# Transformer block with two attentions: where the context's values are projected

**Profiler page.** The page is one execution under the profiler, slowest core; times in us unless marked ns, Lnnn a source line. Parts: engine busy times, 40 slices in busy tenths (PEclk is TensorE's granted clock), DMA queues, the critical chain, the costliest instruction groups (busy, mean ns, idle before and its releaser), DMA issues.

```text
span 265.0 us, 6571 instructions; the slowest of 8 cores (259.3 to 265.0 us)
## 1 busy us (share of the span) xinstructions
PE 231.8 (87%) x1895; PEld 170.6 (64%) x1895; DVE 173.7 (66%) x329; ACT 161.5 (61%) x310; POOL 88.6 (33%) x103
## 2 busy tenths in 40 slices
PE   0096999899999989999989999996998799999995
PEld 0084876655555656556656556653476799999994
DVE  6876367888788896888896888899400568431212
ACT  8365323898788486778687778698635446313221
POOL 7545800033041055211045922047000429523322
PEclk9999999799999999999999999999559999999999
DMA  6998942200110303240003247323400000010001
GB/s 154 249 360 296 340 152 60 60 17 13 38 51 1 102 22 124 54 139 3 2 24 110 65 107 258 102 52 119 148 16 2 0 2 0 2 51 1 2 1 49
DMA packets 12697, 22.21 MB, mean 84 GB/s; under 512 B 3656, under 2 KB 7192, under 8 KB 12664
## 3 DMA queue, kind: packets, MB, share of 16 engines
q1 hardware_dynamic: 11848, 19.57, 24.0%
q0 software_dynamic: 816, 2.23, 2.5%
HBM read 12.08 MB, written 1.74 MB: 52 GB/s over the span
## 4 chain that ended last, share of the span: by engine, by line
PE 72%; issue 8%; DVE 8%; ACT 7%; DMA 3%; ACTq 0%; DVEq 0%; POOL 0%; SPq 0%; POOLq 0%
PE ps L319 26%; PE ps L595 13%; PE ps L563 11%; PE ps L576 8%; PE ps L750 6%; DVE nm L1007 4%; ACT pr L826 3%; DMA craw<-ctx_t 3%; PE ps L608 3%; PE ps L519 1%; PE ps L512 1%; ACT onraw L844 1%; DVE h L987 1%; PE ps L624 1%; PE ps L534 1%
## 5 line engine op out<-in xcount | busy, mean ns | idle before, releaser
L1007 DVE TENSOR_REDUCE nm<-ps 128x1 f32<-128x512 f32 x160 | 101.4, 683 | 20.2 <-PE ps L563 19.6
L826 ACT ACTIVATE pr<-ps 128x512 f32<-128x512 f32 x160 | 86.2, 601 | 16.6 <-PE ps L576 14.1
L576 PE MATMUL ps<-qs,ks 64*128 64x256 f32 x320 | 66.5, 322 | 4.3 <-ACT pr L826 4.0
L563 PE MATMUL ps<-ks,qs 63*128 63x512 f32 x160 | 60.9, 455 | 0.6 <-DVE nm L1007 0.2
L576 PEld LDWEIGHTS ps<-qs,ks 64*128 64x128 f32 x320 | 45.9, 196 | 11.8 <-issue 11.1
L595 PE MATMUL ps<-pr,v 128*17 128x256 f32 x640 | 44.7, 400 | 0.0
L563 PEld LDWEIGHTS ps<-ks,qs 63*128 63x128 f32 x160 | 27.8, 189 | 20.5 <-issue 19.6
L319 PE MATMUL ps<-h,wah 128*128 128x256 f32 x200 | 38.2, 286 | 0.0
L319 PEld LDWEIGHTS ps<-h,wah 128*128 128x128 f32 x200 | 31.2, 193 | 1.2 <-issue 1.1
L924 ACT ACTIVATE gate<-ps,small_sb 128x256 f32<-128x256 f32 x20 | 9.4, 473 | 28.5 <-PE ps L319 28.5
L319 PE MATMUL ps<-h,wal 128*128 128x256 f32 x120 | 25.7, 284 | 0.0
(11 more groups left out here) (126 smaller groups left out, 342.6 us busy)
## 6 DMA issues: line engine op xcount, KB each, us to landing
war<-wa SPq DMA_DIRECT2D x6, 640.0 KB, 5.1
wbr<-wb SPq DMA_DIRECT2D x2, 800.0 KB, 4.8
outs<-onraw SPq DMA_DIRECT2D x8, 128.0 KB, 2.1
qs<-sq POOLq DMA_DIRECT2D x8, 128.0 KB, 2.3
wqk1r<-wqk SPq DMA_DIRECT2D x3, 320.0 KB, 10.8
qs<-sq SPq DMA_DIRECT2D x7, 128.0 KB, 2.4
ks<-sq_v SPq DMA_DIRECT2D x3, 256.0 KB, 4.4
ks<-sq_pr SPq DMA_DIRECT2D x3, 256.0 KB, 2.9
```

The source lines that it names most:

```text
L563: nc.tensor.matmul(ps[:, turn_bank("smax", i, qt), :], qs[rows_of(h, STACK), h // 2, toks], keys_of(p)[0][rows_of(h, STACK), h // 2, :], s ...
L576: ins = nc.tensor.matmul(ps[:, scores_bank(i, pair), (kt % 2) * HALF:(kt % 2) * HALF + HALF], keys_of(p)[0][rows_of(h, ROWS), h // 2, kt * ...
L826: nc.scalar.activation(pr_pairs[pair][:, i % ring, :, :].rearrange("p k n -> p (k n)"), ps[:, scores_bank(i, pair), :], ACT.Exp, scale=SCA ...
L1007: nc.vector.tensor_reduce(nm[:, G % 2, qt, row:row + 1], ps[:, turn_bank("smax", i, qt), :], AX_X, ALU.max, negate=True).then_inc(smax_use ...
```

**Starting point.**

| what | value |
|---|---|
| time, median of 3 executions | 268.62 us (268.07 to 269.07) |
| profiled execution: its own time | 266.71 us |
| profiled execution: span of the slowest core (core 6) | 265.0 us |
| TensorE matmul (PE) busy | 231.8 us, 87% |
| TensorE weight load (PEld) busy | 170.6 us, 64% |
| VectorE (DVE) busy | 173.7 us, 66% |
| ScalarE (ACT) busy | 161.5 us, 61% |
| GpSimd (POOL) busy | 88.6 us, 33% |
| chain that ended last | PE 72%, issue 8%, DVE 8%, ACT 7%, DMA 3% |
| TensorE's score maxima, line 563 | 160 matmuls, 60.9 us busy |
| VectorE's reductions of them, line 1007 | 160, 101.4 us busy |

**Task.**

```python
h1 = _ln(x, n1_g, n1_b)
x = _attn(h1, h1, q1, k1, v1, o1_w, o1_b, heads) + x
h2 = _ln(x, n2_g, n2_b)
x = _attn(h2, context, q2, k2, v2, o2_w, o2_b, heads) + x
h3 = _ln(x, n3_g, n3_b)
proj = h3 @ ff_w1 + ff_b1
a, g = jnp.split(proj, 2, axis=-1)
ff = a * jax.nn.gelu(g, approximate=False) @ ff_w2 + ff_b2
return ff + x

def _attn(x, ctx, wq, wk, wv, wo, bo, heads):
    q, k, v = x @ wq, ctx @ wk, ctx @ wv      # each split into heads
    sim = einsum('bhid,bhjd->bhij', q, k) * dh ** -0.5
    out = einsum('bhij,bhjd->bhid', softmax(sim), v)
    return out @ wo + bo
```

**Patch.** The four context value tiles leave the opening. They become turns of the ring in the first phase, at the second pair of heads 6, 8, 10 and 12 (`VALUES_AT` counts pairs: 13, 17, 21, 25), on TensorE and ScalarE alike. The four tiles of x's values stand one before each of the first four heads' maxima, and in other PSUM banks. The last projection of the first attention, `qkC` (heads 16 to 19), moves from the second place of the opening's maxima to behind the fifth head. The weights of the context's values are kept in another place of SBUF, since they live longer. On VectorE one more of three weight subtractions is made (before, GpSimd had two of them), and the subtraction for `k2A` comes after the split of the normalized features.

```diff
--- before.py
+++ after.py
@@ -82,6 +82,7 @@
 
 PV_AT = {0: (10, 10, 14, 14), 1: (10, 10, 14, 14), 2: (10, 10, 14, 14), 3: (10, 10, 13, 13), 4: (9, 9, 11, 11)}
 MAXIMA_AT = 0
+VALUES_AT = (13, 17, 21, 25)
 
 
 def pv_at(g):
@@ -164,7 +165,7 @@
     wah, wal = ff_lo
     war = ff_raw[1]
 
-    starts = [("wv1", [P, DC, D]), ("wk2", [P, CC, 3 * P]), ("wv2", [P, CC, D])]
+    starts = [("wv1", [P, DC, D]), ("wk2", [P, CC, 3 * P])]
     start_lo, start_raw, (pr,) = place(
         [(n + "h", s, F32R) for n, s in starts] + [(n + "l", s, F32R) for n, s in starts]
         + [("whole_start", [P, 2, N], F32), ("sq_pr", [P, 2, N], F32R)],
@@ -174,8 +175,8 @@
     pr_pairs = [pr[:, 0:2 * RINGS[0], :].rearrange("p (h k) n -> p h k n", k=2),
                 pr[:, 2 * RINGS[0]:2 * sum(RINGS), :].rearrange("p (h k) n -> p h k n", k=2)]
     sq_pr, whole_start = start_lo.pop(), start_lo.pop()
-    wv1h, wk2h, wv2h, wv1l, wk2l, wv2l = start_lo
-    wv1r, wk2r, wv2r = start_raw[3:6]
+    wv1h, wk2h, wv1l, wk2l = start_lo
+    wv1r, wk2r = start_raw[2:4]
 
     (c1, c2, craw), (ot, rsb, onh, onl, tok_pair, tok_last, onraw) = place(
         [("c1", [P, CC, N], F32R), ("c2", [P, N], F32R), ("craw", [P, CC, N], F32)],
@@ -184,10 +185,12 @@
          ("onraw", [P, NG - STORED, HALF], F32)],
     )
 
-    (wbl, wbh, gate, u), (wbr,), (_, qs) = place(
+    (wbl, wbh, gate, u), (wbr,), (_, wv2r), (wv2h, wv2l, _, qs) = place(
         [("wbl", [P, MC, D], F32R), ("wbh", [P, MC, D], F32R), ("gate", [P, 2, HALF], F32), ("u", [P, 4, HALF], F32)],
         [("wbr", [P, MC, D], F32)],
-        [("wb_first", [P, MC, D], F32), ("qs", [P, H // 2, N], F32R)],
+        [("wv2h_", [P, CC, D], F32R), ("wv2r", [P, CC, D], F32)],
+        [("wv2h", [P, CC, D], F32R), ("wv2l", [P, CC, D], F32R), ("wb_rest", [P, MC - 2 * CC, D], F32),
+         ("qs", [P, H // 2, N], F32R)],
     )
     (u1, u2), (ks2,) = place([("u1", [P, MC, HALF], F32R), ("u2", [P, MC, HALF], F32R)],
                              [("ks2", [P, H // 2, N], F32R)])
@@ -382,6 +385,7 @@
             turns += smax_at(i, pair)
             if pair == MAXIMA_AT and maxima_group(i):
                 turns.append(("maxima", maxima_group(i)))
+            turns += [("value", t) for t in range(NT) if 2 * i + pair == VALUES_AT[t]]
             for q, at in ways(i, pair):
                 turns += [("turn", NG * q + g) for g in range(STORED, NG) if at == PE_AT[f"turn {g}"] and q < 3]
                 turns += [("by feature", q, c) for c in (1, 2) if at == PE_AT[f"by feature {c}"] and q < 3]
@@ -401,6 +405,8 @@
             return smax_used, 2 * k + rest[0] + 1
         if kind == "maxima":
             return mt_evac, k + 1
+        if kind == "value":
+            return v_evac, NT + k + 1
         if kind == "turn":
             return tok_scaled, scaled_value(k)
         if kind == "by feature":
@@ -416,9 +422,7 @@
     def turn_wait(*turn):
 
         n = turn_of[turn] - len(TURN_BANKS)
-        if n >= 0:
-            return turn_done(n)
-        return (v_evac, 1) if turn_bank(*turn) == DB else None
+        return turn_done(n) if n >= 0 else None
 
     def last_turn_in_db():
 
@@ -475,7 +479,7 @@
         return xn[:, T % HT, :] if e else xn_start[:, T, :]
 
     def values_bank(a, t):
-        return ((DB, OB, 0, 1), (2, OB, 0, 1))[a][t]
+        return turn_bank("value", t) if a else (OB, 2, 0, 1)[t]
 
     def wqk_part(engine, c):
         return engine.tensor_tensor(wqk1l[:, c, :], wqk1r[:, c, :], wqk1h[:, c, :], ALU.subtract)
@@ -653,24 +657,21 @@
         tile("kA", None)
         f["qB"] = tile("qB", f["k2A"])
         f["kB"] = tile("kB", f["t0"])
-        f["v0"] = values(0, 0, f["k2B"])
-        f["qkC"] = tile("qkC", f["t1"])
+        values(0, 0, f["t2"])
         smax(0, 0), smax(0, 1)
-        f["v1"] = values(0, 1, f["t2"])
+        values(0, 1, f["t1"])
         smax(1, 0), smax(1, 1)
-        f["v2"] = values(0, 2, f["qB"])
+        values(0, 2, f["qB"])
         smax(2, 0), smax(2, 1)
-        f["v3"] = values(0, 3, f["kB"])
+        values(0, 3, f["kB"])
         smax(3, 0), smax(3, 1)
-        f["w0"] = values(1, 0, f["qkC"])
-        f["w1"] = values(1, 1, f["v1"])
         maxima(0)
         smax(4, 0), smax(4, 1)
-        f["w2"] = values(1, 2, f["v2"])
+        tile("qkC", (v_evac, 2))
         smax(5, 0), smax(5, 1)
-        f["w3"] = values(1, 3, f["v3"])
         smax(6, 0), smax(6, 1)
-        pe.wait_ge(v_evac, 2 * NT)
+        pe.wait_ge(v_evac, NT)
+        pe.wait_ge(sq_lo, TILES.index("qkC") + 1)
 
         def pair_of(r, f, sides=(1, 0)):
 
@@ -727,6 +728,9 @@
                             outputs(G, kt)
                 if pair == MAXIMA_AT and maxima_group(i):
                     maxima(maxima_group(i))
+                if 2 * i + pair in VALUES_AT:
+                    t = VALUES_AT.index(2 * i + pair)
+                    values(1, t, turn_wait("value", t))
                 for q, at in ways(i, pair):
                     next_half(q, at)
                 if (i, pair) in FF_FIRST_AT:
@@ -878,15 +882,10 @@
         tile("kA")
         tile("qB")
         tile("kB")
-        values(0, 0)
+        for t in range(NT):
+            values(0, t)
+        maxima(0)
         tile("qkC")
-        for t in range(1, NT):
-            values(0, t)
-        values(1, 0)
-        values(1, 1)
-        maxima(0)
-        values(1, 2)
-        values(1, 3)
 
         def next_half(q, at):
             for c in (0, 1, 2):
@@ -908,6 +907,8 @@
                         outputs(G)
                 if pair == MAXIMA_AT and maxima_group(i):
                     maxima(maxima_group(i))
+                if 2 * i + pair in VALUES_AT:
+                    values(1, VALUES_AT.index(2 * i + pair))
                 for q, at in ways(i, pair):
                     next_half(q, at)
             if i in WEIGHTS_AT:
@@ -1061,20 +1062,22 @@
             normalize(0, T)
         dve.wait_ge(wqk_hi, 1)
         wqk_part(nc.vector, 0).then_inc(wqk_lo[0], 1)
-        tile("k2A")
+        dve.wait_ge(wqk_hi, 2)
+        wqk_part(nc.vector, 1).then_inc(wqk_lo[1], 1)
         for c in range(DC):
             feature_hi(0, c)
             feature_lo(0, c)
+        tile("k2A")
         tile("k2B")
         tile("k2C")
         tile("qA")
         tile("kA")
         tile("qB")
         tile("kB")
-        smax(0, 0), smax(0, 1)
-        tile("qkC")
-        for i in range(1, AHEAD):
+        for i in range(AHEAD):
             smax(i, 0), smax(i, 1)
+            if i == FIRST_MAXIMA_AT + 1:
+                tile("qkC")
         dve.wait_ge(stacked["kA"][1], 16 * 3)
         nc.vector.memset(v2[:, :, :, DH:DH + 1], 1.0).then_inc(consts_made, 1)
 
@@ -1232,9 +1235,8 @@
         nc.gpsimd.memset(ks1[:, :, :].bitcast(F32), 1.0).then_inc(ones_made[0], 1)
         norm(0)
         normalize(0)
-        for c in range(1, DC):
-            pool.wait_ge(wqk_hi, c + 1)
-            wqk_part(nc.gpsimd, c).then_inc(wqk_lo[1], 1)
+        pool.wait_ge(wqk_hi, DC)
+        wqk_part(nc.gpsimd, DC - 1).then_inc(wqk_lo[1], 1)
         weight_lo(0)
         weight_lo(1)
         pool.wait_ge(ones_made[0], 1)
```

**Forecast.** It took TensorE, with VectorE's reductions behind it, to bound the opening, and TensorE heads 6 to 12: 268.6 - 1.4 + 3.0 = 270.2 us, put at 269.9 for a little more absorption, range 267.3 to 271.5.

**After the run.** Change in run time: +3.5%.

The changed kernel takes 278.3 us (median of 7 executions, 276.92 to 278.81); the kernel before, beside it on the same chip, takes 268.62 us. The ratio is 1.035, with a 95% interval of 1.032 to 1.038: slower by 9.7 us. In some executions the cores of one die ran slower than those of the other, as in one of the kernel before at 287.87 us; the medians count these executions, the ratios don't, and where a profile shows it the text names the cores that it reads. The profiled execution is now that of core 5, with a span of 275.2 us.

The account below looks back on a forecast made before the run.

Parts of the forecast that it names:

- Step one: Opening, to the second maxima: context tiles gone and last projection late give 0.6 us, a shorter first cast 0.8; sum -1.4 us.
- Its fourth head at 37.2 us: Opening: predicted start of the fourth head's matmul, from which reductions end at 39.1 and second maxima come at about 47.5 us.
- Step two: Opening: moving a weight subtraction from GpSimd to VectorE shortens the first cast, which took 1.43 us; given 0.8 us.
- Step three: Heads 6 to 12: the context tiles' 3.7 us fall on busy TensorE, some 0.7 us idle absorbs them: +3.0 us.
- its 0.7 us of idle time: Heads 6 to 12, about 12 us: TensorE's idle time that can absorb part of the context tiles' 3.7 us.
- The way to the other side: Tiles fill TensorE's waits, costing 1.2 us; opening's reductions close up, giving back 3.2: 266.6 us; faster by over 0.5%: 0.19.

**Why the prediction was wrong.**

The forecast was 269.9 us, in a range of 267.3 to 271.5; the kernel takes 278.3 us, against 268.6 before. The main cause is the place of the last projection, behind the fifth head. With the projection alone put back, the kernel took 270.6 us: 7.7 of the 9.7 us. In the order of VectorE and GpSimd of before, the late place cost 5.4 to 5.8 us (274.75 against 268.92 us). It costs in two ways, by the order of the work and by TensorE's clock, and the clock is the larger part of the whole loss. With nearly every pause of TensorE in the opening filled by matmuls whose result nobody uses, and the order of all else kept, the kernel took 272.0 us: about 6 us (6.3 by the medians, 5.7 by the ratios) are clock, which the prediction didn't have at all. These parts overlap and do not add up to the loss, as the late place also brings part of the low clock.

- Step one said that the opening gets 1.4 us shorter, 0.6 by the order of the work and 0.8 by a shorter cast, with the second group's maxima at 46.7 us. This is the step that failed. They came at 56.05 us, 7.9 us later than before (48.16).
  - It took for granted that the first head's maxima start as soon as TensorE gets to them. They start when the copies of queries and keys have landed, at 31.9 to 33.3 us over the cores, no earlier than before (31.5 to 34.3). The projection, 1.75 us of TensorE's work, had stood in just that wait. Moved away, it left a pause of 2.6 to 3.3 us, and was still to be done later. With VectorE's and GpSimd's order of before the pause was 1.2 to 1.6 us, so the rest of it comes from the new order.
  - It costed everything at full clock. From 34 to 51 us the granted clock was 0.52, so a value tile of x and its head took 3.6 us in place of 2.0 and the projection 3.71 us in place of 1.75. On that core the first maxima came 12.0 us behind the first head's matmul, in place of 8.1 on cores at full clock, and the second ones 10.8 us behind the first, in place of 8.4. The late projection stood ahead of the sixth head's maxima on TensorE and of their reductions on VectorE, which stood 3.65 us for it.
  - Its count of the order itself was close. From the first to the second maxima it had 8.4 us (39.1 to 47.5); on the cores where the clock stayed up for most of the way between them, the run with only the first pause filled and the one with VectorE's order put back show 8.4 us. With the projection early and the context tiles gone these are 6.0 us, so the late place costs 2.5 us even at full clock. The prediction had the 8.4 us, against 6.8 in the kernel before, but counted them from a start that was 2.1 us too early: it put the first maxima at 39.1 us, and with the first head's matmul where it was, at 33.1 us, and the maxima 8.1 us behind it, they come at 41.2. (Its fourth head at 37.2 us is 0.2 early by its own numbers: 39.17 less 1.75 is 37.4.)
  - It saw that TensorE would wait for VectorE ahead of the first maxima, where two context tiles had filled the gap, but priced that wait without the clock. With the context tiles alone moved the wait was 1.3 us, and behind it the clock fell on all eight cores.
- Step two said that the shorter cast brings 0.8 us. The cast fell from 1.43 to 0.72 us and the projections began 0.8 us earlier in the median of the cores, but the copies set the start of what follows. The same reorder puts the first key tile's subtraction behind the feature splits, so that tile's last copy is issued at 21.93 us in a queue in which the queries' copies stand after it. With the order put back the kernel took 274.75 us: the reorder costs 3.6 us by the medians (2.7 by the ratios) and gains nothing. With it the queries' copies took 4.2 to 4.8 us to land, with the order put back 3.1 to 3.6. That the queue's order is what makes them late is argued from the chain of waits, which holds ten issues in a row from 21.93 to 27.69 us. The 1.5 MB of weight loads in front of the copies don't do it (276.7 us with them moved behind, and the pause as long on six of eight cores).
- Step three said that the four context tiles cost 3.0 us in heads 6 to 12. The direction was right and the size too large: the two groups grew by 1.0 and 0.9 us, 1.9 of the tiles' 3.7 us. Nearly half went into waits of TensorE for ScalarE: in the chain of waits of these two groups ScalarE had 2.0 us before and has none now, where the tiles have 3.7. The busy share of 7.59 of 8.00 us, from which the prediction took its 0.7 us of idle time, hides such waits, as the matmuls of the profile overlap. Moved alone, the tiles make the kernel 1.3 us slower by the ratio (1.0049, interval 1.0011 to 1.0088).
- The way to the other side, reductions that close up and give back 3.2 us, was there in small: with the context tiles alone moved, seven reductions ran without a gap and gave back 1.0 us.

In these runs the low clock comes behind pauses of TensorE, and it makes what follows longer, though not every pause brings it. The trace of the kernel before had a case of it, and it was passed over: TensorE idle from 46.9 to 48.2 us, then a granted clock of 0.53 from 48.0 to 51.5. It had cost little there: from the second to the third maxima that core took 5.82 us, against 5.33 on the three cores whose clock did not fall. The Trainium skill (TensorE: Matmul & The Clock Gate, "Part 1: The HAM clock gate") says that an idle TensorE is gated to 1.2 GHz and that activity lets it go again. The first half agrees with the traces, where the clock fell behind waits of TensorE. The second does not show in the profile's busy time: from 34 to 51 us TensorE was busy for 15.88 of 17.00 us and the granted clock was 0.52. The same page's section "HAM oscillation — how this bites in real kernels" warns of waits for DMA that make the burst behind them start cold; the pause of 3.07 us for a copy, followed by 1.2 GHz from about 35 us, is such a case.

What stays open: why the clock stays down for 16 us under that load, and how much of the 6.3 us belongs to each pause. Filling the first one alone gave 277.5 us, 0.8 less and not clear of the noise, but on seven of the eight cores part of it was left, and the slowest core sets the time. No run tells a single pause from a stretch that is sparse as a whole, since the filling of all pauses removed both.

**What to carry to other kernels.**

Before work is moved out of a stretch, ask what its engine would stand waiting for there: a piece of work that fills a wait is free where it is and needs new room anywhere else. A pause of TensorE can cost more than its own length; here pauses of 1.3 to 3.3 us were followed by half the clock. Look at the granted clock behind every pause of the kernel before, and price the work behind a new pause at both clocks. In a program that runs in order, work that is needed late (here for heads 16 to 19) should not stand ahead of work that another engine is waiting for.

**What the runs showed of the hardware.**

- The clock differs from core to core in one execution of one program. In the profiled execution of the changed kernel core 4 kept 2.4 GHz to about 41 us behind a pause of 2.73 us, had its second maxima at 50.20 us and ended at 268.1 us; core 5, with a pause of 3.07 us, had 1.2 GHz from 35 us, its second maxima at 56.05 us, and ended at 275.2 us.
- Pauses of 1.2 to 3.3 us were followed by the low clock on some or all cores, kernel by kernel. Waits of 0.7 and 0.8 us, all that was left with the pauses filled, were not, on any of the eight cores.
- A second stretch of low clock, at about 175 to 220 us, comes on most cores of the kernels before and after and of the one with all pauses filled, and makes cores differ that opened alike: in the last, cores 3 and 2 had their second maxima at 50.26 and 51.04 us and spans of 263.2 and 270.6 us. None of the edits was aimed at it.
- Useless matmuls can pay: 31 of them, 512 columns each, made the kernel 6.3 us faster (278.3 to 272.0 us).
- With the DMA engines at a share near 1.0, copies of 256 KB from SBUF to SBUF took about 4 to 5 us from issue to landing, and on six of eight cores they took as long when 1.5 MB of loads from HBM had been moved behind them. Earlier copies, issued before 22 us, then took 2.5 us in place of 5 to 6.
